# Segment sums of a state-space layer: four stacked bf16 parts in one matmul per column position, and a burst cut in two parts

### Which function is being tuned?

```python
def _segsum(x):  # [i,j] = sum_{k=j+1..i} x[k] for i>=j, -inf above diag
    L = x.shape[-1]
    lo = jnp.tril(jnp.ones((L, L), bool), -1)
    cum = jnp.cumsum(jnp.where(lo, x[..., None], 0.0), axis=-2)
    return jnp.where(jnp.tril(jnp.ones((L, L), bool)), cum, -jnp.inf)
...
A_c = jnp.transpose(padseq(A * dt2).reshape(b, n_c, CS, H), (0, 3, 1, 2))
L = jnp.exp(_segsum(A_c))
Gm = jnp.einsum('bcihn,bcjhn->bcijh', C_c, B_c)
M = Gm * jnp.transpose(L, (0, 2, 3, 4, 1))
Yd = jnp.einsum('bcijh,bcjhp->bcihp', M, hid_c)
```

### What was edited?

The three parts of `A * dt` and `log_parts` are copied by 16 transfers so that for each chunk position r the 32 rows of the four operands lie on the 128 partitions (`stacked`). The four accumulating 128x128 matmuls of a group become four single matmuls with one 128x32 matrix, each on its own 32 columns of TensorE. The two 1 MB constants become one of 256 KB. A burst among the tiles is spread over two tiles: steps 0 and 1 ahead of the gate's projection of tile 1, steps 2 and 3 behind it, 4 and 5 behind the hidden projection of tile 2, 6 and 7 ahead of its projection out. ScalarE's exponentials are split 4 and 4.

```diff
-        window = sb("window", [P, CS, P], BF16)
-        reached = sb("reached", [P, CS, P], BF16)
+        late = sb("late", [P, 7168], BF16)
+        through = late[:, 0:CS * CS].rearrange("p (i j) -> p i j", i=CS)
+        stacked = late[:, 1024:1024 + 4 * TT * HEADS].rearrange("p (r t h) -> p r t h", r=4, t=TT)
...
                 if g == 1:
-                    sp_.dma_start(window[:, :, :], t_in["window"]).then_inc(window_in, 16)
-                    sp_.dma_start(reached[:, :, :], t_in["reached"]).then_inc(window_in, 16)
+                    sp_.dma_start(through, t_in["through"]).then_inc(through_in, 16)
...
+                if g == 4:
+                    sp_.wait_ge(adt_step, 4)
+                    sp_.wait_ge(parts_ready, 1)
+                    for r in range(4):
+                        for part in range(4):
+                            src = adt3[32 * r:32 * r + 32, part, :, :] if part < 3 else log_parts[32 * r:32 * r + 32, :, :]
+                            sp_.dma_start(stacked[32 * part:32 * part + 32, r, :, :], src).then_inc(stacked_in, 16)
...
-            def exps(blk_no):
+            def exps(blk_no, first, last):
...
-                for w in range(8):
+                for w in range(first, last):
...
-            exps(0)
+            exps(0, 0, 8)
...
+                    prepare = isinstance(j, int) and not last and (half, blk) != (1, 1)
                     if more:
                         first_tap(0 if over else c + 1, n + 1)
+                    if prepare and s == 2:
+                        exps(2 * half + blk + 1, 4, 8)
                     silu_gate(n, s)
...
-                    if s == 1 and isinstance(j, int) and not last and (half, blk) != (1, 1):
-                        exps(2 * half + blk + 1)
+                    if prepare and s == 1:
+                        exps(2 * half + blk + 1, 0, 4)
...
-            def segments(blk_no):
+            def segment(blk_no, w):
...
-                for w in range(8):
-                    m = 8 * blk_no + w
-                    if m >= 2:
-                        pe.wait_ge(exp_done, m - 1)
-                    for i in range(4):
-                        dst = bank[4 + w % 2][:, i * P:(i + 1) * P].rearrange("p (t h) -> p t h", t=HT)
-                        for part in range(3):
-                            pe.matmul(dst, window[:, 4 * w + i, :], adt3[:, part, toks, heads], start=(part == 0), stop=False)
-                        last = pe.matmul(dst, reached[:, 4 * w + i, :], log_parts[:, toks, heads], start=False, stop=True)
-                    last.then_inc(seg_done, 1)
+                m = 8 * blk_no + w
+                if m >= 2:
+                    pe.wait_ge(exp_done, m - 1)
+                for i in range(4):
+                    for r in range(4):
+                        dst = bank[4 + w % 2][32 * r:32 * r + 32, i * P:(i + 1) * P].rearrange("p (t h) -> p t h", t=HT)
+                        last = pe.matmul(dst, through[:, 4 * w + i, :], stacked[:, r, toks, heads], start=True, stop=True,
+                                         skip_group_check=True, tile_position=(0, 32 * r))
+                last.then_inc(seg_done, 1)
...
-                    pe.wait_ge(window_in, 32)
-                    pe.wait_ge(parts_ready, 1)
-                    segments(0)
+                    pe.wait_ge(through_in, 16)
+                    pe.wait_ge(stacked_in, 16 * 16)
+                    for w in range(8):
+                        segment(0, w)
...
                         project(0, s + 1, half + 1 if over else half, hid_done)
+                    prepare = isinstance(j, int) and not last_body and (half, blk) != (1, 1)
+                    if prepare and s == 2:
+                        segment(2 * half + blk + 1, 4)
+                        segment(2 * half + blk + 1, 5)
                     pe.wait_ge(hs_ready, n + 1)
...
+                        if prepare and s == 2:
+                            segment(2 * half + blk + 1, 6)
+                            segment(2 * half + blk + 1, 7)
                         project_out(c - 1, n - 1, s - 1)
...
-                    if s == 1 and isinstance(j, int) and not last_body and (half, blk) != (1, 1):
-                        segments(2 * half + blk + 1)
+                    if prepare and s == 1:
+                        segment(2 * half + blk + 1, 0)
+                        segment(2 * half + blk + 1, 1)
                     if more:
                         pe.wait_ge(sg_ready, n + 1)
                         project(1, s + 1, half + 1 if over else half, gate_done)
+                    if prepare and s == 1:
+                        segment(2 * half + blk + 1, 2)
+                        segment(2 * half + blk + 1, 3)
```

More of the change, by code:

```diff
@@ L192, in build @@
         hk = gc[:, :, :, :].rearrange("p t g i -> p (t g i)").rearrange("p (m t) -> p m t", m=4)
-        of_head = window[:, :, :].rearrange("p i j -> p (i j)")[:, 0:AH * P].rearrange("p (h k) -> p h k", h=AH)
-        wins = window[:, :, :].rearrange("p i j -> p (i j)")[:, AH * P:AH * P + 2048].rearrange("p (n t) -> p n t", n=4)
-        cmpb = reached[:, :, :].rearrange("p i j -> p (i j)")[:, 0:3072].rearrange("p (n t) -> p n t", n=6)
+        of_head = late[:, 0:2048].rearrange("p (h k) -> p h k", h=AH)
+        wins = late[:, 2048:4096].rearrange("p (n t) -> p n t", n=4)
+        cmpb = late[:, 4096:7168].rearrange("p (n t) -> p n t", n=6)
         g1 = carve(512)
@@ L242, in build @@
         parts_ready = sem("parts_ready")
-        window_in = sem("window_in")
+        through_in = sem("through_in")
+        stacked_in = sem("stacked_in")
         sc_done = sem("sc_done")
@@ L1654 @@
 _CONST_INS = {"ident": (P, P), "diag": (P, CS), "expert_no": (P, EXPERTS), "mix": (P, 2), "part_of": (P, 2)}
-_BF16_INS = {"chunk": (P, P), "of_head": (P, AH, P), "ident_b": (P, P), "window": (P, CS, P), "reached": (P, CS, P)}
+_BF16_INS = {"chunk": (P, P), "of_head": (P, AH, P), "ident_b": (P, P), "through": (P, CS, CS)}
 def kernel(**inputs):
@@ L1710 @@
     data["mix"] = np.stack([np.where(first, 1.0, -1.0), np.where(first, 0.0, 1.0)], 1).astype(np.float32)
-    kk, ii, jj = np.arange(P)[:, None, None], np.arange(CS)[None, :, None], np.arange(P)[None, None, :]
-    alike, k_in, j_in = kk // CS == jj // CS, kk % CS, jj % CS
-    through = np.where(ii >= j_in, (k_in > j_in) & (k_in <= ii), (k_in > j_in) | (k_in <= ii))
-    data["window"] = (alike & through).astype(ml_dtypes.bfloat16)
-    data["reached"] = (alike & (ii >= j_in) & (k_in < 3)).astype(ml_dtypes.bfloat16)
+    ki, ii, ji = np.arange(CS)[:, None, None], np.arange(CS)[None, :, None], np.arange(CS)[None, None, :]
+    window = np.where(ii >= ji, (ki > ji) & (ki <= ii), (ki > ji) | (ki <= ii))
+    data["through"] = np.concatenate([window] * 3 + [(ii >= ji) & (ki < 3)]).astype(ml_dtypes.bfloat16)
     data["part_of"] = -np.stack([np.arange(P) % CS >= 1, np.arange(P) % CS >= 2], 1).astype(np.float32)
```

### What does the profiler show before the change?

How to read it: one execution, slowest core, us unless ns; L and a number is a source line. 1 busy time by engine, 2 the same in 40 slices (tenths; PEclk the granted TensorE clock), 3 DMA queues, 4 the chain that set the end, 5 groups by cost and what they waited for, 6 DMA issues and landing times.

```text
span 808.2 us, 15638 instructions
## 1 busy us (share of the span) xinstructions
PE 714.2 (88%) x5791; PEld 469.7 (58%) x5791; DVE 569.0 (70%) x875; ACT 350.1 (43%) x599; POOL 401.3 (50%) x327
## 2 busy tenths in 40 slices
PE   2368998799999999999999999998576999999997
PEld 2154554476666756667666666666354666666654
DVE  5987776437777387774777777775855669687686
ACT  1258886363343534435533434343432425243231
POOL 1535777736776376773767667762001304114050
PEclk9779999799999999999999999999587999999998
DMA  6921100313333123332233233221200000000000
GB/s 211 359 81 27 28 27 2 68 39 66 71 65 60 40 66 66 65 71 49 53 66 72 63 62 77 67 52 54 104 1 0 2 1 2 14 1 2 14 2 26
DMA packets 120122, 44.34 MB, mean 55 GB/s; under 512 B 72832, under 2 KB 118144, under 8 KB 119808
## 3 DMA queue, kind: packets, MB, share of 16 engines
q1 hardware_dynamic: 120064, 43.53, 21.8%
HBM read 34.08 MB, written 1.05 MB: 43 GB/s over the span
## 4 chain that ended last, share of the span: by engine, by line
PE 67%; DVE 14%; POOL 9%; issue 5%; ACT 2%; SPq 1%; DMA 1%; DVEq 0%; POOLq 0%; ACTq 0%
PE bank L1261 29%; PE bank L1421 12%; PE bank L1408 8%; POOL area L473 4%; PE bank L1540 3%; PE bank L1393 3%; PE bank L1521 2%; DVE area L963 2%; DVE wt L849 2%; PE bank L1488 2%; PE bank L1288 2%; PE bank L1504 2%; POOL wt L427 2%; POOL big L497 2%; DVE area L1143 2%
## 5 line engine op out<-in xcount | busy, mean ns | idle before, releaser
L1261 PE MATMUL bank<-xh,wt 128*128 128x512 f16 x640 | 211.4, 385 | 5.4 <-DVE area L963 3.6
L963 DVE SCALAR_TENSOR_TENSOR area<-bank,conv_w_sb,area 128x510 f32<-128x510 f32 (+2 forms) x256 | 189.7, 744 | 31.8 <-ACT area L638 9.3
L427 POOL TENSOR_TENSOR wt<-wring,w_scale 128x512 f16<-128x512 f32 x72 | 76.3, 1061 | 112.3 <-PE bank L1261 96.3
L1261 PE MATMUL bank<-xl,wt 128*128 128x512 f16 x320 | 122.5, 383 | 0.0
L1421 PE MATMUL bank<-big,area 128*128 128x256 f32 (+1 forms) x512 | 121.2, 380 | 0.8 <-DVE area L1009 0.8
L1261 PEld LDWEIGHTS bank<-xh,wt 128*128 128x128 f16 x640 | 62.7, 98 | 94.0 <-issue 26.5
L849 DVE SCALAR_TENSOR_TENSOR wt<-wring,wt 128x512 f16<-128x512 f32 x72 | 79.6, 1106 | 43.5 <-POOL wt L427 43.5
L478 POOL TENSOR_TENSOR ssq<-ssq,area 128x512 f32<-128x512 f32 x64 | 82.6, 1291 | 44.2 <-ACT area L697 44.2
L996 DVE COPY area<-bank 128x512 f32<-128x512 f32 x64 | 43.8, 685 | 80.2 <-PE bank L1393 80.2
L1421 PEld LDWEIGHTS bank<-big,area 128*128 128x128 f32 x512 | 92.4, 190 | 11.2 <-DVE area L1009 1.0
L691 ACT ACTIVATE area<-area 128x512 f32<-128x512 f32 x64 | 40.3, 630 | 131.2 <-DVE area L963 131.2
(11 more groups left out here) (214 smaller groups left out, 1269.8 us busy)
## 6 DMA issues: line engine op xcount, KB each, us to landing
wring<-w_in_dram SPq DMA_DIRECT2D x144, 128.0 KB, 2.3
area<-area SPq DMA_DIRECT2D x128, 64.0 KB, 2.3
big<-w_out_dram SPq DMA_DIRECT2D x1, 4096.0 KB, 21.5
x_sb<-x_dram SPq DMA_DIRECT2D x2, 512.0 KB, 4.5
window<-window_dram SPq DMA_DIRECT2D x1, 1024.0 KB, 8.2
reached<-reached_dram SPq DMA_DIRECT2D x1, 1024.0 KB, 9.9
big<-w_gate_dram SPq DMA_DIRECT2D x1, 1024.0 KB, 5.0
big<-w_up_dram SPq DMA_DIRECT2D x1, 1024.0 KB, 7.9
```

What stands on the lines that cost most here:

```text
L427: pool.tensor_tensor(wt16[:, slot, 0, :, :, :].rearrange("p a k c -> p (a k c)"), wring[:, raw_slot, :, :, :].rearrange("p a k c -> p (a k ...
L963: ins = dve.scalar_tensor_tensor(d[:, :, k:SEQ], s[:, :, 0:SEQ - k], w(TAPS - 1 - k), d[:, :, k:SEQ], ALU.mult, ALU.add)
L1261: last = pe.matmul(dst, left(a, k), right(b, k), start=(k == 0 and i == 0), stop=(k == KE - 1 and i == 2))
```

### How fast was the old version?

| what | before |
|---|---|
| time, median of 3 | 803.97 us (803.06 to 808.12) |
| profiled execution: its own time, span | 810.07 us, 808.2 us |
| busy TensorE / VectorE / ScalarE / GpSimd | 88% / 70% / 43% / 50% |
| chain that ended last, by engine | TensorE 67%, VectorE 14%, GpSimd 9%, issue 5% |
| granted TensorE clock, mean | 0.948 |

### Did it help?

Change in run time: -0.94%.

The changed kernel takes 800.71 us (median of 20 runs, 797.79 to 802.47) and the kernel before 808.38 us (median of 20 runs, 803.06 to 813.85; the 803.97 us of the table above was the median of its first three). The ratio is 0.9906, with a 95% interval of 0.9888 to 0.9923: 7.7 us faster, just under one per cent.

The account below looks back on a forecast made before the run. The prediction took the chain through TensorE, stopped by three bursts of segment sums, to bound the kernel. From 804 us it took 18.6 us for these and added 5 us for the first burst: about 790 us, range 783 to 798.

Parts of the forecast that it names:

- A burst costs 11.7 us, and there are three of them: Segment sums among the tiles: two tiles across a burst take 23.48 us instead of 11.76, three times.
- 5.5 us of a burst stay: Bursts among the tiles: ScalarE's exponentials and table loads leave 4.1 us, with small waits 5.5 us, of 11.7.
- the first burst ends 5 us late: Ahead of the tiles: 16 transfers from one queue delay the burst, ending near 66 us instead of 61.15 us.
- The starting point: Time of the whole kernel before the change, from which the forecast subtracts its gain: 804 us.
- TensorE's part should fall well below half: Matmuls of the bursts: four column positions overlap, as elsewhere, where 64 matmuls took 0.76 us.
- the gate goes ahead: Bursts among the tiles: the gate's projection, until now behind the whole burst, goes ahead of half of it.
- The strongest way to the other side: Split parts make TensorE and ScalarE wait; bursts still cost 11.7 us, transfers 8 us: 812 us; slower by over 1%: 0.08.

### Why the prediction had the direction right and the gain too high

**The main cause of the measured 7.7 us.** Three bursts of segment sums stand among the tiles, and together they cost 12.7 us less: two tiles with a burst took 65.0 us in sum over the three, and take 52.3 us. All of it is busy time of TensorE (59.9 to 47.2 us), because the four narrow matmuls of a group run beside each other; its idle time is 5.1 us in both, because the gate's projection, which now goes ahead of half the burst, fills the longer waits for ScalarE (with the burst left in one piece they came to 10.1 us). The first burst, ahead of the tiles, gave about half of the gain back: its last exponential ends 6.3 us later, because 16 transfers are issued one by one from SyncE's queue between the making of `log_parts` and the first matmul. With the 12 transfers that need no `log_parts` issued ahead, the first burst began 8.3 us earlier and the kernel took 793.4 us instead of 800.7 us. That shows the price directly.

**"A burst costs 11.7 us, and there are three of them" was the step that failed.** It was read from one burst, the second, which was the dearest. A burst costs what two tiles across it take beyond the 11.76 us of two tiles without one. In the trace before, the first and third cost 8.9 and 9.1 us, and a second trace of that kernel has all three lengths again. The second stretch is 2.8 us longer than the first. Half of that is idle time of TensorE (2.58 against 1.17 us): it waits 0.8 us longer for ScalarE's table load and first exponentials, and 0.6 us for weights. The other half is longer busy time (20.89 against 19.53 us), at a clock that was granted at 0.53 from 270.2 to 273.7 us, behind that wait, while the first burst kept 1.00. The timeline of the kernel before shows the two waits in brackets:

```profile
165.74 0.34 PE L1288 MATMUL bank<-area,window 128*128 128x128 bf16 x3 [1.17 <-ACT area L625]
...
270.20 0.34 PE L1288 MATMUL bank<-area,window 128*128 128x128 bf16 x3 [1.97 <-ACT s L625]
```

So the three bursts cost 29.7 us and not 35.1 us before, 17.0 us stay where 16.5 us had been forecast, and the gain is 12.7 us and not 18.6 us. Where the last of the 64 tiles is turned (transposed by TensorE), the net gain was 6.4 us, and 13.6 us had been forecast; of these 7.2 us the mis-sized bursts are 5.9 us and the first burst the rest. (The stage behind that point differs by 3 us between executions of either kernel.)

**That 5.5 us of a burst stay was right as a number, by luck.** Measured were 5.1, 6.6 and 5.3 us. The forecast took ScalarE for the limit: 7.4 us of exponentials and table loads for a whole burst, beside ScalarE's 2.7 us of other work in a single tile of 5.9 us. But the change spreads these exponentials over two tiles, and there ScalarE is busy for only 11.62 of 16.86 us (first stretch), TensorE for 15.40 us. What stays is 3.6 us of TensorE's time beyond the 11.76 us for which two tiles without a burst keep it busy, and 1.5 us in which it idles, 1.3 us of them waiting for exponentials.

**That the first burst ends 5 us late was right in kind and slightly small.** It was said that 16 issues take 7 to 10 us and one landing 2 us, that the burst starts near 61 us and that it ends near 66 us. It was 9.5 us, 1.9 us, 61.7 us and 67.4 us. Half of the last 1.4 us is the later start; the other half is the pace, 5.7 us for the burst instead of 5 us. TensorE had been busy for 0.27 us of the 13 us before 62 us, and from 62 to 70 us its clock was granted at 0.56: from the first start to the last end 16 matmuls took 0.64 us, where they take 0.41 us at a clock of 1.00, and two steps with an exponential took 1.32 us. The Trainium skill's page "DMA: Bandwidth & Descriptors" (section "Anatomy of one DMA — SWDGE (gpsimd) path") puts the fixed cost of a transfer that GpSimd issues at about 2 us, most of it completion. These transfers were issued by SyncE, and their landing of 1.88 us is close to that; the 0.63 us between issues on one queue is what hurt here.

**The starting point was low too.** The forecast subtracted from a median of three runs, 803.97 us; over 20 runs the kernel before has 808.38 us. That is why 790 us missed by 10.7 us although the net gain missed by about 6 us.

**"TensorE's part should fall well below half" was right.** Before, a group of four matmuls started every 0.22 us, 56 ns a matmul. After, four matmuls start within 10 ns of each other and the next four 56 ns later, so four take the time of one. Two steps, 32 matmuls, hold TensorE for 0.56 us until the projection starts (169.45 to 170.01 us below), where eight groups took 1.8 us. Where the second of two steps waits for ScalarE to empty its bank, they hold it for 0.83 us. First rows of the kernel before, then of the changed one:

```profile
165.98 0.33 PE L1288 MATMUL bank<-area,window 128*128 128x128 bf16 x3
...
166.20 0.33 PE L1288 MATMUL bank<-area,window 128*128 128x128 bf16 x3
```

```profile
169.45 0.63 PE L1299 MATMUL bank<-late 128*32 128x128 bf16 x32
170.01 0.39 PE L1273 MATMUL bank<-xh,wt 128*128 128x512 f16 x1
...
172.57 0.90 PE L1299 MATMUL bank<-late 128*32 128x128 bf16 x32 [1.09 <-ACT area L634]
173.40 0.39 PE L1273 MATMUL bank<-xh,wt 128*128 128x512 f16 x1
```

The Trainium skill's page "TensorEngine Tiling (Array Packing)" (section "Theoretical Speedup") gives up to four times for this form. The trace agrees: 14 ns a matmul on average instead of 56 ns. Note that the length of such a row runs to the end of its last matmul, 0.22 us after that one's start, and cannot be divided by the count.

**That the gate goes ahead was right, but it earns all of the gain only together with the narrow matmuls.** With the bursts cut in two parts but the matmuls wide as before, the three bursts cost 6.2 us less: TensorE's idle time fell from 5.1 to 0.7 us, and the matmuls were not shorter. With the narrow matmuls and each burst in one piece, they cost 4.5 us less: TensorE was busy for 9.5 us less but idle for 10.1 us, mostly waiting for ScalarE, and behind the third burst it ran its projections at a clock of 0.57, so that burst gained nothing. Both together save 12.7 us, more than the 10.7 us of the two singles. And since the cut alone needs no transfers, it took 801.4 us, as much as the whole change. The strongest way to the other side, that the split parts make TensorE and ScalarE wait for each other until a burst costs 11.7 us still, did not come about in any of the three bursts.

### What carries over to other kernels?

Read every instance of a repeated stage before you multiply the cost of one by their number, and look at the granted clock beside each: here two of three were a quarter cheaper. When an operand is rearranged by many small transfers, count the issues on their queue between the last input and the first use, and issue those whose inputs exist earlier ahead of the wait. A burst that two engines hand back and forth is shortened by giving the waiting engine other work in the gap; a faster instruction on the waiting engine alone turns in part into idle time (10.1 us here, where it had been 5.1 us), and in the one trace taken of it the clock was lower too.

### What did the runs show of the hardware that was not expected?

- A cast of 128x512 elements on VectorE took 0.43 us in the changed kernel and 3.77 us in the kernel before, where it started 0.1 us after a GpSimd instruction of 3.60 us on a 128x2048 operand. In the changed kernel GpSimd starts that instruction 4.4 us earlier and another cast, of 128x64 elements, took 2.22 us beside it instead of 0.21 us. The Trainium skill's page "SBUF — State Buffer" (section "SBUF: two separate sides") describes a pair of ports that either GpSimd or, for some of its instructions, VectorE holds for a whole instruction; these durations fit it, but no run here isolated it. The earlier start goes with the smaller constants: the GpSimd instruction waits for `bo_sb`, whose transfer is issued behind them on SyncE's queue, at 33.80 us instead of 38.05 us. In all traces of kernels with the large constants it starts at 45.5 to 45.8 us, in all with the small one at 41.0 to 41.8 us. `log_parts` was ready 1.0 us earlier in the changed kernel (50.12 against 51.12 us). The timeline of the kernel before, and then GpSimd and VectorE of the changed one:

```profile
45.79 3.60 POOL L482 TENSOR_TENSOR wqk<-xn,w_scale 128x2048 f16<-128x2048 f32 x1 [5.42 <-DMA bo_sb<-bo_dram]
...
45.90 3.77 DVE L933 CAST area<-decay 128x512 bf16<-128x512 f32 x1
```

```profile
41.42 4.04 POOL L491 TENSOR_TENSOR wqk<-xn,w_scale 128x2048 f16<-128x2048 f32 x1 [0.83 <-DMA bo_sb<-bo_dram]
```

```profile
43.30 2.22 DVE L935 CAST area<-area 128x64 f32<-128x64 uint32 x1
...
48.90 0.43 DVE L945 CAST area<-decay 128x512 bf16<-128x512 f32 x1
```

- Whether TensorE's clock falls in the changed second burst differs between executions: 0.91 in one trace, 1.00 in another, 18.40 and 17.25 us. TensorE had idled for 1.91 us, waiting for ScalarE, in both of them, so that wait alone does not decide it; what else does stays open.
- The stage behind the tiles, with the same instructions in both kernels, took 249.5 to 253.1 us, with a mean granted clock of 0.93 or 0.91. One pair of traces showed 3.5 us of it as if it were gain.
